# Cross-attention block in split fp32: the opening written out for two chunks at once

**Profiler page.** How to read it: one execution, slowest core, us unless ns; L and a number is a source line. 1 busy time by engine, 2 the same in 40 slices (tenths; PEclk the granted TensorE clock), 3 DMA queues, 4 the chain that set the end, 5 groups by cost and what they waited for, 6 DMA issues and landing times.

```text
span 383.6 us, 6252 instructions
## 1 busy us (share of the span) xinstructions
PE 366.9 (96%) x2422; PEld 287.4 (75%) x2422; DVE 258.2 (67%) x443; ACT 171.7 (45%) x224; POOL 80.9 (21%) x71
## 2 busy tenths in 40 slices
PE   7988976899999999999999999999999999999996
PEld 6754564388868986788768885788758985789896
DVE  4982583688847886588857885688847891764351
ACT  3566313843555345644545255544455255431220
POOL 7579003500330024200320025101220020002000
PEclk9999998999999999999999999999999999999999
DMA  7772423035201630143201720143111520100101
GB/s 265 273 205 48 101 64 82 3 82 138 27 2 56 168 82 2 56 100 119 27 12 48 211 30 0 55 119 107 22 54 24 144 27 2 55 2 0 56 0 56
DMA packets 19365, 28.06 MB, mean 73 GB/s; under 512 B 2395, under 2 KB 11407, under 8 KB 19087
## 3 DMA queue, kind: packets, MB, share of 16 engines
q1 hardware_dynamic: 18048, 25.75, 25.4%
q10 hardware_dynamic: 1039, 1.37, 1.0%
q0 software_dynamic: 256, 0.63, 0.6%
HBM read 7.93 MB, written 4.19 MB: 32 GB/s over the span
## 4 chain that ended last, share of the span: by engine, by line
PE 82%; DVE 7%; ACT 4%; DMA 3%; SPq 2%; issue 1%; POOL 0%; ACTq 0%; POOLq 0%
PE ps L840 23%; PE ps L804 23%; PE ps L818 8%; PE ps L693 8%; PE ps L954 6%; PE ps L719 5%; PE ps L864 5%; PE ps L733 3%; DMA q_stack<-neg_max_t 2%; SPq L256 2%; ACT probs L455 2%; DVE xt_lo L659 1%; DMA o_raw<-in_ctx 1%; DVE neg_max L541 1%; DVE x2t_lo L685 1%
## 5 line engine op out<-in xcount | busy, mean ns | idle before, releaser
L455 ACT ACTIVATE probs<-ps 77x1024 f32<-77x1024 f32 x64 | 61.6, 1018 | 53.1 <-PE ps L864 53.0
L473 ACT ACTIVATE h_full<-ps,par 128x512 f32<-128x512 f32 x64 | 44.0, 689 | 83.7 <-PE ps L804 83.7
L840 PE MATMUL ps<-w_hi,h_hi 128*128 128x256 f32 x256 | 75.2, 294 | 0.1
L840 PE MATMUL ps<-w_hi,h_lo 128*128 128x256 f32 x256 | 72.1, 282 | 0.0
L840 PE MATMUL ps<-w_lo,h_hi 128*128 128x256 f32 x256 | 72.0, 281 | 0.0
L372 POOL TENSOR_TENSOR x<-x,b_row 128x1024 f32<-128x1024 f32 x8 | 20.4, 2553 | 210.8 <-PE ps L693 210.8
L840 PEld LDWEIGHTS ps<-w_hi,h_hi 128*128 128x128 f32 x256 | 48.2, 188 | 17.8 <-issue 17.5
L541 DVE TENSOR_REDUCE neg_max<-ps 128x8 fp32r<-128x616 f32 x64 | 48.0, 793 | 8.2 <-PE ps L733 8.1
L596 DVE TENSOR_TENSOR h_lo<-h_full,h_hi 128x1024 fp32r<-128x1024 f32 x32 | 51.7, 1615 | 1.1
L840 PEld LDWEIGHTS ps<-w_lo,h_hi 128*128 128x128 f32 x256 | 48.2, 188 | 0.0
L840 PEld LDWEIGHTS ps<-w_hi,h_lo 128*128 128x128 f32 x256 | 48.2, 188 | 0.0
(11 more groups left out here) (91 smaller groups left out, 532.9 us busy)
## 6 DMA issues: line engine op xcount, KB each, us to landing
q_stack<-qt_hi SPq DMA_DIRECT2D x64, 128.0 KB, 2.6
x<-in_x SPq DMA_DIRECT2D x8, 512.0 KB, 3.9
q_stack<-qt_lo SPq DMA_DIRECT2D x32, 128.0 KB, 2.6
out<-x SPq DMA_DIRECT2D x7, 512.0 KB, 2.8
q_stack<-neg_max_t SPq DMA_DIRECT2D x8, 256.0 KB, 4.3
h_full<-in_w1T SPq DMA_DIRECT2D x1, 1024.0 KB, 7.4
h_full<-in_w2T SPq DMA_DIRECT2D x1, 1024.0 KB, 9.3
probs<-in_wkvT ACTq DMA_DIRECT2D x1, 512.0 KB, 5.8
```

Source lines behind the costliest of these rows:

```text
L455: act.activation(probs[0:NK, g % PTR, :, :], PAIR[g % 2][0:NK], ACT.Exp, scale=SCALE).then_inc(S["exp_ready"], 1)
L473: act.activation(h_full[:, f, :], BANK[CD[f % 2]], ACT.Silu, bias=par[:, B1 + f:B1 + f + 1]).then_inc(S["h_full_ready"], 1)
L840: last = pe.matmul(BANK[CD[s]][:, q * D:(q + 1) * D], h[a][:, f, (2 * s + q) * P:(2 * s + q + 1) * P], w2[w][:, f, :], start=(f == 0 and q ...
```

**Timings so far.**

| | before |
|---|---|
| median of 3 runs | 384.92 us (383.3 to 384.96) |
| profiled execution, its time | 385.33 us |
| profiled execution, its span | 383.6 us |
| TensorE matmul busy | 366.9 us (96%) |
| VectorE busy | 258.2 us (67%) |
| ScalarE busy | 171.7 us (45%) |
| GpSimd busy | 80.9 us (21%) |
| first pair scores of the first, the second chunk | 32.68 us, 64.03 us |
| first matmul of the first steady phase | 95.77 us |

**Task.**

```python
q = layernorm(q_x, ln_q_g, ln_q_b) @ Wq.T
kv = layernorm(kv_x, ln_kv_g, ln_kv_b) @ Wkv.T
...
attn = jnp.einsum('bhqd,bhkd->bhqk', q, k) * scale
attn = jax.nn.softmax(attn, axis=-1)
out = jnp.einsum('bhqk,bhkd->bhqd', attn, v)
out = out.transpose(0, 2, 1, 3).reshape(B, Nq, D)
x = q_x + out @ Wo.T + bo
h = jax.nn.silu(x @ W1.T + b1)
x = x + h @ W2.T + b2
return x
```

**Change tried.** The two first chunks are no longer run by the phases; their instructions are written out for each engine. The first chunk's scores need only the high part of its queries, and its eight maxima are taken by VectorE in a row, tile by tile. The second chunk's rows are normalised by ScalarE and split by VectorE behind those maxima; its scores are made in halves, one bank each, between the first chunk's pair scores and values; its pair scores start ahead of the first chunk's output projection. Keys go through DRAM to the stacked rows. In all phases the row of maxima is stored for each pair by its own DMA with its own semaphore.

```diff
@@ sync
+            def stack_maxima(c):
+                sp.wait_ge(S["mt_ready"], upto(c, 1, 1))
+                for g in range(NP):
+                    sp.dma_start(f32(query_rows(c)[3:P:HALF, g, :]), f32(neg_max_t[g:H:NP, :])
+                                 ).then_inc(max_row_loaded[g], 16)
...
-                sp.dma_start(f32(q_stack[3:P:8, :, :]), f32(neg_max_t[:]).unsqueeze(1).broadcast_to([H, NP, C])
-                             ).then_inc(S["q_stack_loaded"], 16)
@@ gpsimd
+            for t in range(KT):
+                pool.wait_ge(S["q_full_ready"], t + 1)
+                pool.tensor_tensor(qt[1][:, t, :], f32(qt[1][:, t, :]), f32(qt[0][:, t, :]),
+                                   ALU.subtract).then_inc(S["q_first_lo_ready"], 1)
+            stack_queries(pool, FIRST, 2, 0, "q_rest_loaded")
+            split_weight(wo, wo_raw, "wo")
+            pool.wait_ge(S["k_rows_loaded"], 3 * 16)
             choose_keys(0)
@@ scalar
+            for q in range(QT):
+                act.activation(xn[:, q, :], xs[1][:, q, :], ACT.Identity, scale=rstd[:, q:q + 1],
+                               bias=mean_rstd[:, q:q + 1]).then_inc(S["xn_ready"], 1)
+            query_hi(FIRST, AB_BANKS, 1)
@@ vector
+            for s in range(QT * KT):
+                first_max(s)
+            dve.wait_ge(S["mt_ps"], upto(FIRST, 1, 1))
+            dve.tensor_copy(neg_max_t[:], BANK["B"][0:H, :]).then_inc(S["mt_ready"], 1)
+            for k in range(KT):
+                turned_lo(SECOND, CD_BANKS, k)
+            for t in range(KT):
+                queries_lo(SECOND, CD_BANKS, t)
+
+            for n in range(8):
+                half_max(n)
+            save_o(FIRST, 0)
...
@@ tensor
+            pair_scores(FIRST, 0)
+            pair_scores(FIRST, 1)
+            for n in range(3):
+                project_part(SECOND, CD_BANKS, 1, n)
+            for n in range(6):
+                half_score(n)
+            pair_scores(FIRST, 2)
+            pair_scores(FIRST, 3)
+            half_score(6)
+            half_score(7)
+            values(FIRST, 0)
...
+            values(FIRST, 3)
+            half_score(14)
+            half_score(15)
+            turn_max(SECOND, BANK["C"])
+
+            pair_scores(SECOND, 0)
+            pair_scores(SECOND, 1)
+            turn_o(FIRST, 0)
+            turn_o(FIRST, 1)
+            pair_scores(SECOND, 2)
...
+            project_o(FIRST, 1)
+            values(SECOND, 2)
+            turn_residual(FIRST)
+
+            up_tile(FIRST, 0)
+            values(SECOND, 3)
...
-                if first(core):
-                    pe.wait_ge(S["v_ready"], B)
-                    keep_busy(BANK["B"], 10)
```

**Outcome.** Change in run time: +2.5%.

The kernel became slower: the ratio of after to before is 1.0251, 95% interval 1.0182 to 1.0320. Four executions took 392.73 to 401.81 us (median 397.35 us) beside a median of 384.14 us over four executions before. They differ by their mean granted clock on TensorE: 0.990 in the shortest, 0.960 in the longest.

What follows compares the result with a forecast made beforehand. VectorE was taken to bound the path to the first pair scores, a full TensorE everything behind about 96 us. Savings 3.1 + 4 + 1.7 less 3.3 made 5.5 us off 384.9 us: 379.4 us, range 375.5 to 384.5.

Steps and rivals of the forecast that it cites:

- expected 4 us of it back: Opening, 44.00 to 74.45 us: second chunk's attention starts earlier, interleaves with first chunk's output projection; 4 of 4.0 + 2.0 us idle return.
- forecast to begin at about 46 us: Second chunk's attention in the opening: begins about 46 us instead of 64 us, its maxima running beside the first chunk's exponentials.
- The slow stretch comes back, 1.7 us: Opening, between 59.48 and 64.03 us: TensorE's 4.55 us at mean clock 0.62 lost 1.7 us, expected back.
- 3.1 us to the first pair scores: VectorE path to first chunk's pair scores: 1.4 us from normalising on ScalarE plus 1.7 us from smaller maxima transfers saved.
- Plus 3.3 us for the second chunk's new wait: TensorE between second chunk's last maximum and pair scores: about 0.7 us copy and 2.6 us transfer, adding 3.3 us.
- The rival: Opening: GpSimd's added work delays pair scores past 35 us, unfilled waits lower the clock; about 389 us; slower given 0.11.

**Why the prediction was wrong.**

The forecast was 379.4 us, 5.5 us under the 384.9 us of before; the kernel became 2.5% slower. The main cause is the third chunk's front, the work from its statistics to its row maxima. The change puts it on VectorE from the middle of the second chunk's division on, and the opening ends with that chain. From the first transposes of the second chunk's output to the first steady matmul the kernel took 21.3 us before and 33.0 us after; with dummy transposes put into TensorE's waits to keep the clock up that stretch still took 31.3 us and the kernel 393.23 us. With such dummy transposes and that front taken earlier, from a second load of its rows, the stretch took 20.1 us and the kernel 380.63 us, 1.1% under the kernel before. With the same dummy transposes and the order mended, but the load left where the change has it, they were 21.65 us and 382.11 us. Without any dummy transposes, the early front took 381.49 us at a mean clock of 0.991, where the changed kernel took 392.73 us at 0.990.

Point by point:

- The step that failed: the sum counted 6.0 us in which TensorE idles between 44.00 and 74.45 us, expected 4 us of it back, and let everything behind the second chunk's values stand as before, without a reason. In that time VectorE was at work on the third chunk: its statistics and normalising stood at 60 to 70 us. The change drew the second chunk's attention forward over that place and put the third chunk's front at the end. The missing term was 31.3 - 21.3 = +10.0 us.
- What lay ahead was over-sized, but the right way. All of the 5.5 us lies ahead of the second chunk's output. With the dummy transposes that output was turned 3.1 us sooner than before (71.39 us, with the clock at 0.92 in the 21 us ahead of it), and 4.0 us sooner with the order mended and the clock at 1.00 (70.46 us). That kernel reached the first steady matmul at 92.11 us, 3.7 us sooner than before. The second chunk's attention, forecast to begin at about 46 us, began at 55.20 us, and at 50.44 us with the dummy transposes.
- "The slow stretch comes back, 1.7 us": the opposite. TensorE ran at half clock for 19.68 us in the profiled execution. From the first chunk's first values to the second chunk's first pair scores that kernel took 55.20 - 38.57 = 16.6 us, and 11.6 us with dummy transposes in the waits: 5.0 us lost.
- "3.1 us to the first pair scores" was over-sized: they moved from 32.68 to 31.16 us, 1.5 us. The low rows of the queries came last: their four stores were issued one after the other from 24.66 to 28.73 us, behind the low keys' 4.8 us trip to DRAM. The trace has no landing time for the small stores of the maxima, issued from 28.77 us on; no wait behind the low rows is put down to them.
- "Plus 3.3 us for the second chunk's new wait", for a copy and a transfer behind its last maximum, was near: from the start of the transposes of its maxima (52.17 us) to its pair scores (55.20 us) is 3.0 us, of which TensorE idled 2.42 us.
- The rival, 389 us by GpSimd's first key selection and a clock that falls over some 10 us, had the clock's fall right and GpSimd wrong. GpSimd finished the selected keys at 30.55 us and the pair scores began at 31.16 us, so it held up nothing.

A sum with the right terms, for the changed kernel with dummy transposes in its waits: -3.1 us to the second chunk's output, +10.0 us behind it, and +1.1 us in the steady phases (391.6 - 102.69 = 288.9 us against 287.8 us) make +8.0 us; its span was 391.6 us against 383.6 us. Some 1.0 us of the middle term is the third chunk's transposes, which before lay ahead of that point. The last of the three is not explained. The maxima's eight stores with a wait each are what the change left in those phases, but no run took them back.

**What to carry to other kernels.**

When a change starts one piece of work earlier, ask whose idle time it takes: a gap on one engine's row may hold another chunk's latency chain, and the gain in front is paid back where that chain lands. Sum the opening up to a point that both versions share, the first steady matmul here, rather than to the point that the change speaks of. Where waits appear on TensorE, price them with the clock that follows, and try the same order with the waits filled before judging the order.

**What the runs showed of the hardware.**

A subtraction of VectorE from SBUF to SBUF that usually takes 1.23 us took 3.29 us at 85.39 us, on the path of the last stretch. GpSimd was adding over 128x1024 elements from 84.83 to 87.60 us, and the subtraction ended 1.08 us behind that, so it looks as if it waited until the addition was through. That addition belongs to the third chunk and follows its normalising; with the order mended it ran from 71.75 to 74.14 us, and the subtraction, from 75.09 us on, took 1.23 us. So about 2 us of the stretch's loss (3.29 - 1.23, an estimate) came with the order in this way. GpSimd's row after:

```profile
84.83 2.77 POOL L370 TENSOR_TENSOR x<-x,bo_row 128x1024 f32<-128x1024 f32 x1 [3.79 <-DVE xn L646]
```

The kernel before shows the same at 96.49 us (3.31 us, beside a GpSimd addition of 2.61 us from 96.10 us). The Trainium skill, page "SBUF — State Buffer", section "Who interferes with whom", says that a VectorE instruction with two SBUF inputs contends with a GpSimd instruction that reads SBUF, and calls the pair of ports that they share an exclusive lock; the trace agrees, 3.29 us against 1.23 us, ended behind the addition.

Single executions of one program differed by up to 9 us along with TensorE's granted clock: with the third chunk early and no dummy transposes, 381.49 us at a mean clock of 0.991 and 390.44 us at 0.955. In the changed kernel the clock fell to 1.2 GHz behind a stretch (31.16 to 38.57 us) in which TensorE was busy 5.62 of 7.41 us. With dummy transposes in those waits it was busy 7.14 of 7.47 us there (31.37 to 38.84 us), the 11.60 us that follow ran at 1.00, and four executions stayed within 2.6 us; but from 50.44 to 71.39 us, where it was busy 19.09 of 20.95 us, the clock was 0.92.
